# Sparse graph attention: packing of the adjacency matrix shifted by one block, and the key searches moved among the dots

### What is the reference?

```python
def _L0_gnn_ref(x, adj, weight, bias, node_w, edge_w):
    node_att = jax.nn.softmax(x @ node_w, axis=0)
    h = x @ edge_w
    e = h @ h.T
    e = jnp.where(adj > 0, e, NEG_BIG)
    edge_att = jax.nn.softmax(e, axis=1)
    combined_att = node_att * edge_att
    support = x @ weight
    output = adj * combined_att @ support
    return output + bias

h = jnp.maximum(_layernorm(x, axis=-1), 0.0)
x = x + _L0_gnn_ref(h, adj, ...)
h = jnp.maximum(_layernorm(x, axis=-1), 0.0)
x = x + _L1_gnn_ref(h, adj, W)
```

### Which lines change?

In a step, TensorE packed units 0 to 7 of the group: 0 and 1 beside the projections, 2 to 7 between the products, in pairs. Now units 2 and 3 stand beside the projections, 4 to 7 between the products (after three and after seven of the ten pairs), and units 0 and 1 of the next group at the end of the step. ScalarE converts units 2 and 3 between the copies at the start of the step, and units 0 and 1 of the next group ahead of the aggregation copies of blocks 2 and 3, no longer behind the softmax. VectorE takes the first pair's keys ahead of all dots instead of after ten of twenty, and the second pair's after fourteen instead of behind `by_slot`. In `edge_list` the operations on the logits (`es`, maximum, its three bf16 parts) move from among the first operations on the list to among the searches.

```diff
@@ -665,9 +665,13 @@
                     norm_root(a, bf.front, 1)
                 for b in (0, 1):
                     ott(2 * b)
+                    if b == 0:
+                        conv(2, wd)
                     ott(2 * b + 1)
                     if n == NG + 2:
                         norm_rows(a, bf.front, 4 + b)
+                    if b == 0:
+                        conv(3, wd)
                     aggregate(b)
                 if n == NG + 1:
                     norm_root(a, bf.front, 0)
@@ -676,9 +680,10 @@
                     a.activation(tab[:, :], eps_t[:, :], ACT.Exp)
                 if n == NG + 2:
                     norm_rows(a, bf.front, 6)
-                for u in range(2, UNITS * GB):
+                for u in range(4, UNITS * GB):
                     conv(u, wd)
                 for b in (2, 3):
+                    conv(b - 2, ahead)
                     aggregate(b)
                 if at_:
                     g, k = at_
@@ -687,8 +692,6 @@
                         a.activation(pr[:, b, :], es[:, b, :], ACT.Exp, bias=sm[:, 1, b:b + 1],
                                      accum_out=sm[:, 2, b:b + 1])
                     a.drain().then_inc(L["den"], 1)
-                conv(0, ahead)
-                conv(1, ahead)
                 if at_:
                     a.wait_ge(L["less"], g + 1)
                     a.activation(pe_, ee[:, 1, :], ACT.Exp).then_inc(L["pexp"], 1)
@@ -773,9 +776,11 @@
             t.sem_inc(L["proj"], 2)
 
             def body(wd, ls, at_, ag_):
-                def pack(u):
-                    if wd:
-                        unit_pack(t, wd[0], u, (0, 1))
+                ahead = wd[0] + 1 if wd and not (isinstance(wd[0], int) and wd[0] + 1 >= NG) else None
+
+                def pack(u, group=wd and wd[0]):
+                    if group is not None:
+                        unit_pack(t, group, u, (0, 1))
 
                 def proj(b):
                     if not ag_:
@@ -846,11 +851,9 @@
                             last.then_inc(L["v"], 1)
                 aggregate(1, 1)
                 proj(0)
-                if at_:
-                    pack(0)
+                pack(2)
                 proj(1)
-                if at_:
-                    pack(1)
+                pack(3)
                 if at_ and ag_:
                     t.wait_ge(L["aggc"], GB * ag_[0] + 2)
 
@@ -870,15 +873,13 @@
                                                     gx_b[:, at(g * GB + b), c * D:(c + 1) * D],
                                                     start=(c == 0), stop=(c == 2))
                             last.then_inc(L["exp_g"], 1)
-                exp_g(0, GT // 4)
-                pack(2)
-                pack(3)
-                exp_g(GT // 4, GT // 4 + 2)
+                exp_g(0, 3)
                 pack(4)
                 pack(5)
-                exp_g(GT // 4 + 2, GT // 2)
+                exp_g(3, 7)
                 pack(6)
                 pack(7)
+                exp_g(7, GT // 2)
                 if at_:
                     g, k = at_
                     t.wait_ge(L["ohe"], g + 1)
@@ -904,6 +905,9 @@
                                                                         (n % TILES + 1) * P],
                                         m3[:, n // TILES, 0:3], start=True, stop=True)
                     last.then_inc(L["mx"], 1)
+                pack(0, ahead)
+                pack(1, ahead)
+                if at_:
                     if isinstance(g, int) and g == NG - 1:
                         norm_transposes(t, bf.front, 0)
             staged(t, body, 1)
@@ -944,44 +948,40 @@
 
 
                 ti, tw = ia.bitcast(I32), ib.bitcast(I32)
-                if at_:
-                    d.wait_ge(L["es"], at_[0] + 1)
-                    d.scalar_tensor_tensor(es, pr, -1e30, es_sums, ALU.mult, ALU.add)
                 then(d, d.tensor_copy(ti, t16[:, k, :, :]))
-                if at_:
-                    d.tensor_reduce(sm[:, 0, :], es, AX, ALU.max)
                 then(d, d.tensor_scalar(ti, ti, KEY - 1, None, ALU.bitwise_and))
-                if at_:
-                    d.tensor_scalar(sm[:, 1, :], sm[:, 0, :], -1.0, None, ALU.mult)
-                    d.tensor_copy(m3[:, :, 0], sm[:, 0, :])
-                d.tensor_copy(cf, ti)
-                if at_:
-                    d.drain().then_inc(L["smax"], 1)
-                    d.tensor_tensor(sm[:, 4, :], sm[:, 0, :], m3[:, :, 0], ALU.subtract)
-                else:
-                    d.drain()
+                then(d, d.tensor_copy(cf, ti))
                 then(d, d.tensor_tensor(wf, t16[:, k, :, :], cf, ALU.subtract))
-                if at_:
-                    d.tensor_copy(m3[:, :, 1], sm[:, 4, :])
                 then(d, d.tensor_scalar(tp.bitcast(I32), wf.bitcast(I32), MASK, None, ALU.bitwise_and))
-                if at_:
-                    d.tensor_tensor(m3[:, :, 2], sm[:, 4, :], m3[:, :, 1], ALU.subtract)
-                    d.drain().then_inc(L["m3"], 1)
                 for v in range(BPW):
                     if v + 1 < BPW:
                         d.tensor_tensor(r1, (wf, r1)[v > 0], tp, ALU.subtract)
                     then(d, d.tensor_tensor(e48[:, :, v * SLOTS:(v + 1) * SLOTS], tp, cf, ALU.add))
                     if v + 1 < BPW:
                         then(d, d.tensor_scalar(tp.bitcast(I32), r1.bitcast(I32), MASK, None, ALU.bitwise_and))
+                if at_:
+                    d.wait_ge(L["es"], at_[0] + 1)
+                    d.scalar_tensor_tensor(es, pr, -1e30, es_sums, ALU.mult, ALU.add)
                 for b in range(GB):
                     d.max(s16[:, b, 0:8], e48[:, b, :])
                 d.drain()
+                if at_:
+                    d.tensor_reduce(sm[:, 0, :], es, AX, ALU.max)
                 for b in range(GB):
                     d.match_replace(e48[:, b, :], s16[:, b, 0:8], e48[:, b, :], -1.0)
                 d.drain()
+                if at_:
+                    d.tensor_scalar(sm[:, 1, :], sm[:, 0, :], -1.0, None, ALU.mult)
+                    d.tensor_copy(m3[:, :, 0], sm[:, 0, :])
+                    d.drain().then_inc(L["smax"], 1)
+                    d.tensor_tensor(sm[:, 4, :], sm[:, 0, :], m3[:, :, 0], ALU.subtract)
                 for b in range(GB):
                     d.max(s16[:, b, 8:16], e48[:, b, :])
                 d.drain()
+                if at_:
+                    then(d, d.tensor_copy(m3[:, :, 1], sm[:, 4, :]))
+                    d.tensor_tensor(m3[:, :, 2], sm[:, 4, :], m3[:, :, 1], ALU.subtract)
+                    d.drain().then_inc(L["m3"], 1)
                 d.tensor_scalar(wf, s16, float(KEY), None, ALU.is_ge)
                 d.tensor_scalar(tw, s16.bitcast(I32), 23, None, ALU.logical_shift_right)
                 d.tensor_reduce(alpha[:, grp(g)], cnt[:, k, :, :], AX, ALU.add)
@@ -1133,15 +1133,15 @@
                 if n == NG + 2:
                     norm_squares(d, bf, 4)
                     norm_squares(d, bf, 5)
-                if at_:
-                    dots(*at_, 0, GT // 4)
                 if wd:
                     keys(d, *wd, 0, (0, 1))
                 if at_:
-                    dots(*at_, GT // 4, GT // 2)
-                    by_slot(*at_)
+                    dots(*at_, 0, 7)
                 if wd:
                     keys(d, *wd, 1, (0, 1))
+                if at_:
+                    dots(*at_, 7, GT // 2)
+                    by_slot(*at_)
                 if wd:
                     edge_list(d, *wd, at_)
                 elif at_:
```

### What did one profiled run look like?

The page is one execution under the profiler, slowest core; times in us unless marked ns, Lnnn a source line. Parts: engine busy times, 40 slices in busy tenths (PEclk is TensorE's granted clock), DMA queues, the critical chain, the costliest instruction groups (busy, mean ns, idle before and its releaser), DMA issues.

```text
span 915.6 us, 12364 instructions
## 1 busy us (share of the span) xinstructions
PE 521.3 (57%) x3644; PEld 426.2 (47%) x3644; DVE 462.7 (51%) x1862; ACT 348.6 (38%) x718; POOL 396.0 (43%) x465
## 2 busy tenths in 40 slices
PE   4775517365775766758666687852013475445651
PEld 3564305164664646647555677742012354334540
DVE  4577645474756656565666267562002232224764
ACT  3676523263434435444330355770001111113454
POOL 3235446412553424535164500045773766674302
PEclk9798657577797787978777799995656867767885
DMA  9774775627565376564122300034442433342412
GB/s 311 280 253 159 274 279 209 204 105 263 206 241 200 107 263 215 220 218 163 67 81 58 81 1 1 1 117 139 104 107 52 103 85 89 90 105 67 130 46 72
DMA packets 39309, 132.04 MB, mean 144 GB/s; under 512 B 6609, under 2 KB 23889, under 8 KB 35153
## 3 DMA queue, kind: packets, MB, share of 16 engines
q1 hardware_dynamic: 22736, 84.87, 25.1%
q0 software_dynamic: 16512, 46.49, 18.6%
HBM read 118.69 MB, written 12.65 MB: 143 GB/s over the span
## 4 chain that ended last, share of the span: by engine, by line
PE 30%; issue 17%; DVE 16%; another core or an unknown queue 16%; ACT 10%; DVEq 3%; DMA 3%; SPq 2%; ACTq 1%; POOLq 1%; POOL 0%
PE bank L1479 7%; PE bank L819 7%; PE bank L758 5%; PE bank L868 3%; PE bank L1658 2%; PE bank L790 2%; ACT work L615 2%; DVE fs L1051 2%; ACT work L1490 2%; PE bank L249 2%; DMA table_h<-front 1%; ACT work L698 1%; DVE front L1019 1%; DVEq L1208 1%
## 5 line engine op out<-in xcount | busy, mean ns | idle before, releaser
L713 POOL DMA_INDIRECT work<-table_h,work x160 | 158.1, 988 | 204.3 <-PE bank L819 104.4
L1479 PE MATMUL bank<-work 128*128 128x257 f32 x320 | 110.1, 509 | 153.5 <-issue 92.3
L1393 POOL DMA_INDIRECT work<-table_y,idx x160 | 155.4, 971 | 91.8 <-issue 55.5
L615 ACT ACTIVATE work<-work 128x2048 bf16<-128x2048 f32 x64 | 121.8, 1903 | 102.2 <-remote 54.7
L1479 PEld LDWEIGHTS bank<-work 128*128 128x128 f32 x320 | 78.9, 256 | 174.8 <-issue 95.6
L819 PE MATMUL bank<-work 128*128 128x128 f32 x640 | 108.1, 338 | 31.7 <-DVEq L1097 25.9
L819 PEld LDWEIGHTS bank<-work 128*128 128x128 f32 x640 | 101.5, 249 | 33.5 <-DVEq L1097 24.9
L1051 DVE CUSTOM_DVE_ANT_0 fs<-work,bank 128x256 f32<-128x256 f32 x160 | 57.6, 418 | 62.0 <-remote 33.4
L758 PE MATMUL bank<-work 128*128 128x256 bf16 x512 | 81.0, 320 | 8.7 <-ACT work L615 8.5
L1355 DVE SCALAR_TENSOR_TENSOR fs<-work 128x256 f32<-128x256 f32 x32 | 13.6, 425 | 136.4 <-ACTq L1507 79.3
L868 PE MATMUL bank<-gx,front 128*128 128x256 bf16 (+1 forms) x480 | 63.4, 282 | 21.7 <-issue 16.1
(11 more groups left out here) (240 smaller groups left out, 926.9 us busy)
## 6 DMA issues: line engine op xcount, KB each, us to landing
work<-in_adj SPq DMA_DIRECT2D x32, 2048.0 KB
table_y<-work SPq DMA_DIRECT2D x8, 520.0 KB, 4.0
gx<-in_x SPq DMA_DIRECT2D x8, 512.0 KB, 8.5
table_h<-front SPq DMA_DIRECT2D x8, 512.0 KB, 4.6
front<-in_x POOLq DMA_DIRECT2D x8, 512.0 KB, 5.2
out<-gx SPq DMA_DIRECT2D x8, 512.0 KB
work<-table_h,work POOLq DMA_INDIRECT x160
work<-table_y,idx POOLq DMA_INDIRECT x160
```

Source lines behind the costliest of these rows:

```text
L615: a.activation(abf[:, h, :], adu[:, b % 2, h, :], ACT.Copy, accum_out=cnt[:, k, b, h:h + 1]).then_inc(L["conv"], 1)
L713: p.indirect_dma_start(gat[:, k, n, :], None, table_h, bass.IndirectOffsetOnAxis(ix[:, k, n:n + 1], 0)) \
L1393: p.indirect_dma_start(gt2[:, k, n % GT, :], None, table_y, bass.IndirectOffsetOnAxis(idx[:, n:n + 1], 0)) \
L1479: last = t.matmul(bank[4 + b % 2][:, 0:DY], otf[:, b % 2, q, :], gt2[:, k, b * TILES + q, 0:DY], start=(q == 0), stop=(q == TILES - 1))
```

### What were the times without the change?

| | |
|---|---|
| median of three runs | 928.12 us (925.32, 928.12, 937.6) |
| profiled execution, its time and its span | 917.3 us, 915.6 us |
| TensorE matmul, busy | 521.3 us (57%) |
| TensorE weight load, busy | 426.2 us (47%) |
| VectorE, busy | 462.7 us (51%) |
| ScalarE, busy | 348.6 us (38%) |
| GpSimd, busy | 396.0 us (43%) |
| chain that ended last | PE 30%, issue 17%, DVE 16%, another core or an unknown queue 16%, ACT 10% |
| DMA, mean over the span | 144 GB/s |
| granted TensorE clock, mean | 0.765 |

### What was expected?

In the attention stage's six middle steps no engine is full; the step is as long as the handovers between TensorE, VectorE and ScalarE. Gains 18 + 12 less 10 make 20 us, so 908 us, 8 in 10 within 888 to 927.

### What happened to the run time?

Slower: a run takes 2.5% more time than it did.

The changed kernel took 948.81 us (942.98 to 952.68, ten runs) beside 926.72 us (917.91 to 937.6, ten runs) for the kernel before: a ratio of 1.0252, 95% interval 1.0211 to 1.0293. It is slower by about 22 us. The profiled execution took 949.49 us and its span is 947.8 us, against 915.6 us for the span of before.

The account below looks back on a forecast made before the run.

Parts of the forecast that it names:

- Faster, 908 us in 888 to 927: Whole kernel: 908 us, 8 in 10 within 888 to 927; faster by over 2% given 0.50, within 2% 0.40.
- the two gains in its sum, 18 and 12 us: Attention stage's six middle steps: 18 us from TensorE's waits for VectorE's keys, 12 us from ScalarE's moved conversions.
- That TensorE's wait for the keys goes, 18 us: Second pair's first pack: with keys ahead of all dots, most of TensorE's 18.3 us in five waits goes.
- That the moved conversions, no longer behind the softmax, give 2 us in each of six steps: ScalarE, between softmax and edge-weight exponential: two conversions move into its wait for the aggregation, 2 us a step, 12 us.
- That the second keys cost zero where they were put: VectorE: last keys leave the stretch after the dots, last search 0.75 us, return before the last six dots; counted zero.
- That the packs of block 0 fit into TensorE's wait for the scaled weights: TensorE, end of the step: a pair of packs takes 3.26 us and fits into waits of 25.9 us in six.
- The 10 us given back for conversions among the copies and for the waits that the profile calls remote: Conversions of 1.91 us between the step's first copies, about 1 us a step, plus remaining remote waits; 10 us off for both.
- The way to a slower kernel: Last dots behind second keys, conversions and matrix loads: remote wait in three or four steps, about 6 us each, 948 us.

### Why was the prediction wrong?

The main cause: VectorE's keys of the second pair (its search for the largest numbers of two blocks), with the packs that they wait for (TensorE's products that turn bits of the matrix into the numbers searched), now stand ahead of the last six dots, and so between the end of a group's first ten gathers (the early ones) and the slot sums, in which VectorE lays out the dots for TensorE. On the mean of five steps that way grew from 10.1 to 13.9 us. The 4 us that the change wins behind it, up to the scaled weights for the aggregation, are not kept: the next step's indices depend on TensorE, whose completions are held up until the second ten gathers (the late ones) are over. With the new order of keys and dots and the packing as before, the kernel took 947.27 us, 1.0305 (1.0225 to 1.0385) of the kernel before; the whole change measured 1.029 on that chip. With both searches put back and the packing shifted it took 931.73 us, 1.0136. With only the second keys put back it was 1.0032 (0.9993 to 1.0071), on another chip. That the order of keys and dots costs the time is shown by these runs; why it does is read from the traces.

**Faster, 908 us in 888 to 927: wrong.** It is 948.81 us, slower by 2.5%. Neither of the two gains in its sum, 18 and 12 us, came out as time.

**That TensorE's wait for the keys goes, 18 us: right as a wait, wrong as time.** The 18.3 us in five waits are gone from the list. But TensorE's wait for the slot sums rose from 8.9 us (in five, with a further 8.6 us put down to issue) to 40.7 us in seven. A wait that is removed counts only if what TensorE hands over next comes sooner. Here that was again held up by the gathers, and after them by VectorE.

**That the moved conversions, no longer behind the softmax, give 2 us in each of six steps: about right as a local gain, and worth nothing.** With the keys as before, conversions and packing bring the scaled weights 1.7 us sooner behind the first late gather (9.4 to 7.7 us), with the earlier keys 4 us (5.4). The stretch from that gather to the next indices stayed at 23.0 and 23.4 us. With the late gathers left out of both kernels, the changed one came within 7.4 us of the other instead of 22: the way from the slot sums to the scaled weights was 1.2 us shorter in a step and the way to the slot sums only 1.7 us longer.

**That the second keys cost zero where they were put: the step that failed.** They are 2.8 us of VectorE in either place. Behind the slot sums they ran beside TensorE's aggregation of 6 us, and the tail that they lengthened had slack under the late gathers. In front of the last dots they had little, and brought a wait of 2.1 to 2.8 us for the packs. The term was sized at 0. The way to the slot sums is 3.8 us longer on the mean of five steps, 19 us in all, and the kernel 22 us. Putting these keys alone back took the ratio from 1.0252 to 1.0032, some 20 us. Not all of the 3.8 us is theirs: with them back, that way was still 11.8 us, on a chip that is 1.8% slower.

**That the packs of block 0 fit into TensorE's wait for the scaled weights: right by the rows of the profile, wrong by the semaphores that tell other engines.** The wait fell from 25.9 to 9.9 us, but the completions came up to 10 us behind the ends of the rows, and VectorE waited 26.5 us ahead of the edge starts, its first operation of a step on a product of TensorE. This looked like the whole loss. It was not: with the edge starts put ahead of the packs the wait moved to the next product (43.5 us) and the time stayed at 1.0202 (1.0126 to 1.0277), and with both searches put back and the packing still shifted the kernel measured 1.0136 (1.0059 to 1.0212), with 23.2 us still waited there, while the kernel before, built again, measured 1.0095 against itself. Whether the packing costs anything is not told apart from nothing.

**The 10 us given back for conversions among the copies and for the waits that the profile calls remote.** The remote waits were named but not understood, and put beside matrix loads. In the row that the forecast took them from, a conversion that starts at 330.23 behind 9.76 us of waiting, the pack that it waits for had ended by its row at 322.79, and its update came at 330.20; a DMA's update stands at 330.14, so that a load may have come in almost as late. VectorE's remote waits ahead of the dots, which come with TensorE's late completions, alone rose by 21 us.

**The way to a slower kernel.** The forecast had 948 us, with a chance of 0.10 for slower, for late results in front of the last dots: 6 us in three or four steps. The place was near, as the last dots do stand behind the second keys. That the time was met is luck: the remote waits came with GpSimd's gathers, with or without matrix loads, and what was lost is 4.6 us in the mean of five steps.

Open: by which path ten gathers hold up TensorE's completions. Leaving the late ones out took the delay away, but that removes their issue on GpSimd and their data alike; neither was tried by itself. Open too is how the loss divides between the second keys and the rest of the change, as the changed kernel and the one with only these keys back never ran on one chip.

### What carries over to other kernels?

Before moving work into an engine's idle time, ask whether that wait sets the next hand-over or is slack under something else: here two stretches of ten gathers pace the step; 4 us won beside the late ones changed nothing, and with work put between the end of one stretch and the start of the next the mean step grew by 4.6 us. When a row of TensorE has long ended and its reader still waits on "remote", compare the row's end with the semaphore's update before blaming loads. To size a change of two parts, run each part alone on one chip, and the whole beside them: the conspicuous new wait (26.5 us ahead of the edge starts) was still 25.0 us with the second keys alone put back, at a time of 1.0032 of the kernel before.

### What did the runs show of the hardware?

While GpSimd issued ten gathers, one each 1.25 us, TensorE's semaphore updates came up to 10.7 us behind the modelled ends of its rows, also for a bf16 product of four columns, and ran level again about 2 us after the last gather. From 190 to 600 us of the changed kernel, 40 of the 55 updates during such a stretch or up to 2.4 us behind it were over 1 us late, and none of the 73 others over 0.04 us. With the late gathers left out they were level to 0.1 us at the place of the late ones. VectorE's dots and ScalarE's conversions kept their length: 0.42 us for a dot and 1.90 us for a conversion, beside gathers and elsewhere.

The Trainium skill, "SBUF — State Buffer", section "SBUF: two separate sides", says that engine ports and DMA ports of SBUF are disjoint, so that a DMA cannot be slowed by a compute operation or the other way about, and that TensorE never waits for another on its port. What was measured, L832's row ending at 364.84 and its update at 375.02, and the delay gone with the gathers, shows that gathers issued by GpSimd can hold up what TensorE hands over. Whether the path leads over SBUF is not shown; for what other engines see of TensorE, the measurement decides.

The same kernel, built twice and timed on the same chip, gave 924.63 and 922.37 us, 0.25% apart by the medians, with a ratio of 1.0095 (1.0035 to 1.0156). A difference under 1% between two kernels is not safely told apart in such a measurement.
